# B and C of a group in one accumulation group, and expert-weight splits over three steps

### Which function is being tuned?

```python
zxbcdt = x_t @ W_in
z = zxbcdt[:, :D_INNER]
xBC = zxbcdt[:, D_INNER:D_INNER + CONV_CH]
dt = zxbcdt[:, D_INNER + CONV_CH:]
xBC = jax.nn.silu(xBC * w_last + conv_b)
...
y = jnp.einsum('bhpn,bn->bhp', h, Cm) + D[None, :, None] * x
...
h = jax.nn.gelu(jnp.einsum('td,edf->tef', xt, W1) + b1, approximate=False)
out = jnp.einsum('tef,efd->ted', h, W2) + b2
```

### What does the change do?

B and C of a group come from five matmuls with 128 output rows (B in rows 0 to 63, C in rows 64 to 127 of one bank) instead of ten with 64. One tanh works on 128x384; the gate is two operations of 64x384, the first of which writes C down to partitions 0 to 63. The bank that this leaves free (5) is given to the second transpose of y, which no longer waits for the gates of the group; the third, in bank 4, does. The split of one expert goes over three steps: ScalarE's W1 parts; then ScalarE's W2 high part and VectorE's W1 parts; then VectorE's W2 low part. So the splits run from step 3 to step 29. ScalarE's and VectorE's loops over steps 22 to 27 are unrolled, and `c_ready`, for which the loads of the common expert's columns wait, is given in step 30 instead of step 28.

```diff
-        BC = [ar.take(2 * GT * P, D_STATE).rearrange("p (a t) -> p a t", a=2) for _ in range(2)]
-        Bs, Cs = [[b[:, a] for b in BC] for a in range(2)]
+        BC = [ar.take(2 * GT * P).rearrange("p (a t) -> p a t", a=2) for _ in range(2)]
+        Bs, Cs = [[b[0:D_STATE, a] for b in BC] for a in range(2)]
...
-        T2_BANK = (6, 4, 5)
+        T2_BANK = (6, 5, 4)
...
+        EMB_NEEDED = 17
+        SPLIT_END = 3 * EXPERTS + 3
...
+        def part_of(group, part):
 
             n = group.n
-            return n // 2 - 2 if isinstance(n, int) and 4 <= n < SPLIT_END and n % 2 == 0 else None
-
-        def low_of(group):
-
-            n = group.n
-            return n // 2 - 2 if isinstance(n, int) and 4 <= n < SPLIT_END and n % 2 == 1 else None
+            return (n - 3) // 3 if isinstance(n, int) and 3 <= n < SPLIT_END and (n - 3) % 3 == part else None
...
         # SyncE
-                e = low_of(group)
+                e = part_of(group, 2)
                 if e is not None and e + 1 < EXPERTS:
                     sp.wait_ge(cv_hi, e + 1)
                     sp.wait_ge(cv_lo, e + 1)
-            for n in range(-1, SPLIT_END):
+            for n in range(-1, EMB_NEEDED):
                 step(Group(n // 2, n % 2))
 
             sp.wait_ge(pad_zeroed, 32)
...
         # ScalarE
-                        act.activation(BC[par], ps[0:D_STATE, b:b + 2, 0:384], ACT.Tanh, scale=inv_in[0:D_STATE, 0:1]).then_inc(th_done, 1)
+                        act.activation(BC[par][:, 0], ps[:, b, 0:384], ACT.Tanh, scale=inv_in[:, 0:1]).then_inc(th_done, 1)
...
-                e = high_of(group)
+                e, e2 = part_of(group, 0), part_of(group, 1)
                 if e is not None:
                     act.wait_ge(ld_stage, 64 * (EXPERTS + e + 1))
                     act.wait_ge(sc_v, SC_ALL)
...
                     act.activation(W1A[:, e, :], stage[:, 0:D_FF], ACT.Identity, scale=scale[:, 2:3])
-                    act.activation(W1D[:, e, :], stage[:, D_FF:2 * D_FF], ACT.Identity, scale=scale[:, 2:3])
+                    act.activation(W1D[:, e, :], stage[:, D_FF:2 * D_FF], ACT.Identity, scale=scale[:, 2:3]).then_inc(cv_first, 1)
...
-                if e is not None:
-                    act.activation(W2hi[:, e].rearrange("p c d -> p (c d)"), stage[:, 2 * D_FF:STAGE], ACT.Identity, scale=scale[:, 3:4]).then_inc(cv_hi, 1)
-
-            pipeline(act, step, loop0=SPLIT_END, last=FIRST_LAST)
+                if e2 is not None:
+                    act.activation(W2hi[:, e2].rearrange("p c d -> p (c d)"), stage[:, 2 * D_FF:STAGE], ACT.Identity, scale=scale[:, 3:4]).then_inc(cv_hi, 1)
+
+            for n in range(-1, FIRST_LAST):
+                step(Group(n // 2, n % 2))
...
         # VectorE
-                    n = P if q < 3 else D_STATE
-                    dst = zx[par][:, q] if q < 3 else BC[par]
-                    dve.scalar_tensor_tensor(dst, dst, 1.0, ps[0:n, b:b + 2, 0:384], ALU.add, ALU.mult).then_inc(silu_done, 1)
+                    if q < 3:
+                        dst = zx[par][:, q]
+                        dve.scalar_tensor_tensor(dst, dst, 1.0, ps[:, b:b + 2, 0:384], ALU.add, ALU.mult).then_inc(silu_done, 1)
+                    else:
+                        dve.scalar_tensor_tensor(Cs[par], BC[par][D_STATE:P, 0], 1.0, ps[D_STATE:P, b, 0:384], ALU.add, ALU.mult)
+                        dve.scalar_tensor_tensor(Bs[par], Bs[par], 1.0, ps[0:D_STATE, b, 0:384], ALU.add, ALU.mult).then_inc(silu_done, 1)
...
-                if isinstance(group.n, int) and group.n == LOOP1:
+                if isinstance(group.n, int) and group.n == GROUPS:
                     dve.wait_ge(cv_hi, EXPERTS)
                     dve.wait_ge(cv_lo, EXPERTS)
...
-                e = low_of(group)
+                e, e2 = part_of(group, 1), part_of(group, 2)
                 if e is not None:
-                    dve.wait_ge(cv_hi, e + 1)
+                    dve.wait_ge(cv_first, e + 1)
...
                     dve.scalar_tensor_tensor(W1B[:, e, :], stage[:, 0:D_FF], scale[:, 2:3], W1A[:, e, :], ALU.mult, ALU.subtract)
-                    dve.scalar_tensor_tensor(W2lo[:, e].rearrange("p c d -> p (c d)"), stage[:, 2 * D_FF:STAGE], scale[:, 3:4],
-                                             W2hi[:, e].rearrange("p c d -> p (c d)"), ALU.mult, ALU.subtract).then_inc(cv_lo, 1)
+                if e2 is not None:
+                    dve.wait_ge(cv_hi, e2 + 1)
+                    dve.scalar_tensor_tensor(W2lo[:, e2].rearrange("p c d -> p (c d)"), stage[:, 2 * D_FF:STAGE], scale[:, 3:4],
+                                             W2hi[:, e2].rearrange("p c d -> p (c d)"), ALU.mult, ALU.subtract).then_inc(cv_lo, 1)
...
-            pipeline(dve, step, loop0=SPLIT_END, last=FIRST_LAST)
+            for n in range(-1, FIRST_LAST):
+                step(Group(n // 2, n % 2))
...
         # TensorE
-                            for i in range(2):
-                                c0 = PROJ + i * D_STATE
-                                last = nc.tensor.matmul(ps[0:D_STATE, b + i, 0:384], W[0:n, c0:c0 + D_STATE], T[0:n].rearrange("p k t -> p (k t)"),
-                                                        start=m == 0, stop=m == 4)
+                            last = nc.tensor.matmul(ps[:, b, 0:384], W[0:n, PROJ:IN_W], T[0:n].rearrange("p k t -> p (k t)"),
+                                                    start=m == 0, stop=m == 4)
...
                     at_least(pe, y2_done, 3 * prv.n + max(k + 1, 2))
-                    if k == 1 and valid(group):
+                    if k == 2 and valid(group):
                         at_least(pe, silu_done, 4 * (group.n + 1))
```

More of the change, by code:

```diff
@@ L350, in build_kernel @@
         sc_b = sem("sc_b")
+        cv_first = sem("cv_first")
         cv_hi = sem("cv_hi")
@@ L501, in build_kernel @@
         LOOP0, LOOP1 = 8, 28
-        SPLIT_END = 2 * EXPERTS + 4
+        EMB_NEEDED = 17
+        SPLIT_END = 3 * EXPERTS + 3
         C_LOOP0, C_LOOP1 = 22, 28
@@ L520, in patch_pipeline @@
                     besides(n)
-        def high_of(group):
+        def part_of(group, part):
             n = group.n
-            return n // 2 - 2 if isinstance(n, int) and 4 <= n < SPLIT_END and n % 2 == 0 else None
-        def low_of(group):
-            n = group.n
-            return n // 2 - 2 if isinstance(n, int) and 4 <= n < SPLIT_END and n % 2 == 1 else None
+            return (n - 3) // 3 if isinstance(n, int) and 3 <= n < SPLIT_END and (n - 3) % 3 == part else None
         FIRST_LAST = GROUPS + 1
@@ L745, in common_step @@
                     load_c_rows(nxt)
-            for n in range(SPLIT_END, GROUPS):
+            for n in range(EMB_NEEDED, GROUPS):
                 step(Group(n // 2, n % 2))
```

### Where does the old version spend its time?

The page is one execution under the profiler, slowest core; times in us unless marked ns, Lnnn a source line. Parts: engine busy times, 40 slices in busy tenths (PEclk is TensorE's granted clock), DMA queues, the critical chain, the costliest instruction groups (busy, mean ns, idle before and its releaser), DMA issues.

```text
span 1374.4 us, 34385 instructions
## 1 busy us (share of the span) xinstructions
PE 1277.7 (93%) x11284; PEld 1077.8 (78%) x11284; DVE 1000.9 (73%) x2516; ACT 879.9 (64%) x1613; POOL 744.9 (54%) x843
## 2 busy tenths in 40 slices
PE   6985899999999999999969999999999999999996
PEld 5984677777777777777857777877788999999995
DVE  3865878888889988889835788865565666666663
ACT  2222568888888888888756556655555655666553
POOL 5002567777777777777630013302027888888883
PEclk9998999999999999999979999999999999999998
DMA  8985312433344331222323443445444333333330
GB/s 204 254 214 154 87 50 87 127 116 108 119 127 126 115 118 63 87 86 78 98 87 91 135 118 109 123 129 156 126 121 113 104 103 99 105 105 102 107 85 8
DMA packets 129717, 156.27 MB, mean 114 GB/s; under 512 B 13311, under 2 KB 109193, under 8 KB 129454
## 3 DMA queue, kind: packets, MB, share of 16 engines
q1 hardware_dynamic: 116480, 123.60, 30.9%
q0 software_dynamic: 13024, 30.96, 8.4%
q10 hardware_dynamic: 80, 0.00, 0.0%
HBM read 99.97 MB, written 57.04 MB: 114 GB/s over the span
## 4 chain that ended last, share of the span: by engine, by line
PE 54%; DVE 18%; issue 10%; DMA 7%; ACT 6%; SPq 2%; POOL 2%; DVEq 0%; POOLq 0%; ACTq 0%
PE ps L2014 11%; PE ps L1950 8%; PE ps L1795 4%; PE ps L2040 4%; PE ps L2042 4%; PE ps L2041 4%; PE ps L1817 3%; DMA w_all<-in_x_dram 3%; DVE arena L1345 3%; PE ps L1963 2%; PE ps L1965 2%; PE ps L1964 2%; PE ps L1829 2%; DMA arena<-in_L_ffn_W_dram 2%; PE ps L1799 2%
## 5 line engine op out<-in xcount | busy, mean ns | idle before, releaser
L1673 DVE SCALAR_TENSOR_TENSOR arena<-arena,g_scale 128x512 f16<-128x512 f32 x156 | 116.3, 747 | 122.1 <-ACT arena L1125 122.1
L1122 ACT ACTIVATE arena<-ps,inv_h 128x512 f32<-128x512 f32 x156 | 105.3, 675 | 133.1 <-PE ps L2014 133.1
L2014 PE MATMUL ps<-arena,w_all 128*128 128x256 f16 x1560 | 180.6, 272 | 1.1 <-DVE arena L1683 1.1
L920 POOL DMA_INDIRECT arena<-ffn_rows,arena x96 | 157.5, 1640 | 29.3 <-issue 29.0
L2014 PEld LDWEIGHTS ps<-arena,w_all 128*128 x1560 | 150.8, 97 | 20.2 <-issue 1.3
L1950 PE MATMUL ps<-arena,w_all 128*128 128x384 f16 (+1 forms) x900 | 157.2, 327 | 6.6 <-DMA arena<-n_cols 3.2
L2040 PE MATMUL ps<-w_all,arena 128*128 x624 | 153.5, 246 | 2.0 <-DVE arena L1698 1.7
L577 POOL TENSOR_TENSOR arena<-arena 128x768 f32<-128x768 f32 x60 | 130.1, 2189 | 46.1 <-DVE arena L1379 46.1
L1104 ACT ACTIVATE arena<-ps,inv_h 128x768 f32<-128x768 f32 (+1 forms) x90 | 79.9, 888 | 116.9 <-PE ps L1950 108.1
L2042 PE MATMUL ps<-w_all,arena 128*128 x624 | 153.5, 246 | 0.0
L2041 PE MATMUL ps<-w_all,arena 128*128 x624 | 153.5, 246 | 0.0
(11 more groups left out here) (295 smaller groups left out, 3326.4 us busy)
## 6 DMA issues: line engine op xcount, KB each, us to landing
ffn_rows<-arena SPq DMA_DIRECT2D x30, 579.0 KB, 3.5
arena<-in_txt_dram SPq DMA_DIRECT2D x128, 96.0 KB
arena<-in_L_ffn_W_dram SPq DMA_DIRECT2D x18, 576.0 KB, 5.8
w_all<-in_x_dram SPq DMA_DIRECT2D x16, 588.0 KB
n_cols<-arena SPq DMA_DIRECT2D x30, 288.0 KB, 3.3
arena<-n_cols SPq DMA_DIRECT2D x30, 288.0 KB, 3.0
out_dram<-arena SPq DMA_DIRECT2D x88, 96.0 KB
ffn_rows<-arena SPq DMA_DIRECT2D x29, 289.5 KB
```

The source lines that it names most:

```text
L920: pool.indirect_dma_start(tok_row[t.r][k], None, ffn_rows, bass.IndirectOffsetOnAxis(ap=row_ids[:, i:i + 1], axis=0), bounds_check=ROWS - ...
L2014: last = nc.tensor.matmul(o, W[0:n, bass.ds(e, 1), c * P:(c + 1) * P], r, start=m == 0, stop=m == 4)
```

### How long did it take before?

| what | value |
|---|---|
| median of 3 runs | 1382.58 us (1380.63 to 1383.24) |
| profiled execution, its own time | 1376.26 us |
| span of the profiled execution | 1374.4 us |
| TensorE matmul busy | 1277.7 us (93%), 11284 matmuls |
| VectorE busy | 1000.9 us (73%) |
| ScalarE busy | 879.9 us (64%) |
| GpSimd busy | 744.9 us (54%) |
| granted TensorE clock, mean | 0.98 of full speed |

### What did the forecast say?

TensorE was taken to bound the first stage; 15 us from saved matmuls plus 3 us of waits, less 2 us at the common expert's start, gave 16 us faster: 1366.5 us, range 1354 to 1379 us.

### Faster or slower?

Change in run time: -0.72%.

The changed kernel takes 1372.3 us (median of 4 runs, 1370.3 to 1372.6) where the kernel before takes 1381.6 us: a ratio of 0.9928 with a 95% interval of 0.9911 to 0.9945, so about 10 us faster. Timed again later it took 1368.9 us against 1380.0 us (medians); the ratio on record for it is again 0.9928 (0.9900 to 0.9956). Its profiled execution took 1372.51 us.

The account below looks back on a forecast made before the run.

Parts of the forecast that it names:

- 15 us of saved matmuls: First stage: five of ten B and C matmuls dropped per group, 24.7 us over 30 groups, about 60% reaching the end.
- 3 us of saved waits: First stage: the transpose of y in bank 5 no longer waits for the gate; counted as 3 us over the stage.
- TensorE sets the pace: First stage: TensorE, busy 113.6 of 120 us against VectorE 107.2 and ScalarE 103.5, was taken to set the pace.
- The price of the second gate: VectorE's gate of 0.94 us becomes two operations of some 0.57 us each, 0.2 us more per group.
- nearly as tight: First stage: VectorE, idle 2.0 us per step of 18.54, becomes nearly as tight as TensorE with 0.82 us less.
- removes no work: First stage: spreading the splits only evens steps that already take about the same time mid-stage; no gain counted.
- The handover, 2 us forecast: Start of the common expert, now behind later splits and later column loads: 2 us lost.

### Why was the prediction right or wrong?

The forecast was 16 us faster (1366.5 us), and 10 us were measured (1372.3 us, and 1368.9 us later); the direction was right and the time within the range, but the reasons behind the sum were not. The 15 us of saved matmuls and 3 us of saved waits in the sum brought nothing to the stage on top of the spread splits, and 12.2 and 4.3 us that the sum left out took their place: that the time lies within the range is luck.

The numbers below are of the first stage, measured by itself. A step is the distance from one decay matmul of TensorE (the one of 128x288) to the next, the stage is 29 steps, and a light step is one of the shorter ones of its kernel; the handover is the time from the last decay matmul to the first matmul of the common expert.

**The main cause of the gain is the spread of the splits, with the loops written out, and not the saved matmuls.** A kernel with both of these and B and C as before took 521.4 us for the 29 steps of the stage, against 537.9 before and 522.0 to 522.1 with the whole change; it took 1366.6 us in all. Written-out loops alone gave 4.3 us of the stage, the spread on top of them 12.2 us, the merge on top of both nothing (0.6 us slower). The spread with the loops kept was not tried.

**The step that failed: that TensorE sets the pace, so that 60% of the 24.7 us of its 150 saved matmuls reach the end.** The price was right: a matmul of 384 columns starts 0.165 us after the last one whether it has 64 or 128 output rows, and TensorE is busy 21.7 us less. The share was wrong: in the changed kernel it is zero. With the five matmuls issued twice, which gives TensorE all of that time back, the stage took 522.2 us, the same. In the kernel before, with its splits as they were, the merge alone gave 2.0 us of the stage and a ratio of 0.9978 in the whole: there the matmuls of B and C are on the path in every other step. TensorE was read as the pace because it was busy 113.6 of 120 us; but the trace before was a mixture of steps of 18.41 and 19.26 us, whose path ran through the splits. Once the splits are spread, a light step takes 17.54 us with ten matmuls, all of it TensorE's own work. Take five matmuls and 0.82 us off that, and a second loop with less slack takes over. The chain of waits of the changed kernel in a light step (start, duration):

```profile
567.04 0.55 PE ps L1862 x3
567.59 1.64 PE ps L1799 x10
...
571.36 2.93 PE ps L1831 x18
...
575.57 1.65 PE ps L1799 x10
577.25 0.27 ACT arena L989
577.51 0.80 ACT arena L990
...
578.34 0.96 DVE arena L1343
...
582.33 0.56 DVE arena L1345
...
582.90 0.11 DVE arena L1346
...
583.54 0.47 DVE ps L1354
...
584.09 0.59 DVE arena L1363
...
584.72 0.55 PE ps L1862 x3
```

From one last transpose of y (567.04) to the next (584.72) it is 17.68 us, the light step. About 10.2 us of it are TensorE's (projections, decay, output projection, state product); then it runs over ScalarE's tanh (L990), VectorE's gate, softplus, the two gates of C and B (L1345, L1346) and y, back to TensorE's last transpose of y. The matmuls of B and C are not in it; the gates are. TensorE is busy 16.81 of the 17.68 us.

**The price of the second gate: right in size, wrong in place.** Forecast was 0.2 us per group. From the start of the one gate of 64x768 to the start of y's first operation (L1353, in the changed kernel L1354) it was 0.95 us; from the start of the first of the two gates of 64x384 it is 1.13 us. In the changed kernel, and the line that ends the stretch in the kernel before, whose gate starts at 573.97 us:

```profile
582.33 0.56 DVE L1345 SCALAR_TENSOR_TENSOR arena<-arena,ps 64x384 f32<-64x384 f32 x1
583.46 0.55 DVE L1354 TENSOR_TENSOR ps<-ps,arena 128x384 f32<-128x384 f32 x1
```

```profile
574.92 0.55 DVE L1353 TENSOR_TENSOR ps<-ps,arena 128x384 f32<-128x384 f32 x1
```

That is 0.18 us more, as forecast. But the gates stand in the loop that sets the step, where the forecast only made VectorE "nearly as tight": with the gate of C left out a light step fell from 17.68 to 17.35 us and the stage by 12.6 us. Two short operations pay twice what an operation costs apart from its elements. The Trainium skill, "VectorE: DVE Perf Modes", section "The TRN2 errata", says of the latency of SBUF between instructions that "a single large tile pays it once; many small tiles pay it per-tile". The trace agrees in the sum, with one of the two operands here in PSUM: 0.94 us for 768 columns, 0.56 and 0.55 us for 384 each.

**That spreading "removes no work" and so brings nothing: wrong, and the largest miss.** The work is the same, its place is not. In the pair of steps that split an expert before, the path went over 2.2 us of VectorE's splits (L1490 and what follows it) ahead of the decay (L1379), and in the other step over ScalarE's (L1072, L1082). The chain of waits of the kernel before:

```profile
465.69 0.93 DVE w_all L1490
...
467.86 0.46 DVE arena L1379
...
476.40 1.74 PE ps L1799 x10
...
481.45 0.93 ACT w_all L1072
...
484.82 1.24 ACT w_all L1082
...
486.39 0.47 DVE arena L1379
```

Against a light step of 17.54 us a pair of 18.41 and 19.26 us costs 2.6 us per expert; the three steps of the kernel with the spread and without the merge cost 1.1 us per expert (17.54, 17.54, 18.6), since two of the three hide theirs. For nine experts this is 13.5 us, worked out, and 12.2 us measured.

**The loops written out: seen in the diff, missing from the sum.** Written out alone, ScalarE's and VectorE's loops over steps 22 to 27 gave 4.4 us in steps 22 to 28. Most of it is one race. In the loop VectorE's product of 128x768 starts 0.58 us after its decay, written out 0.49 us; GpSimd's starts after 0.54 us in steps 23, 25 and 27. Where GpSimd is first, VectorE's product takes 2.58 us instead of 0.96, and these three steps take 18.8 instead of 17.54 us. Why VectorE is 0.09 us later in the loop, the traces don't show.

**Waits of y on the gate, 3 us forecast for the transpose that moved to bank 5.** The second transpose no longer waits for the gate, but the product of B and C, right behind it, does (1.6 us in 120 us in the changed kernel's second trace, where the transpose had waited 1.5 us), and the third transpose waits for y itself (1.9 us). The wait moved; this term was not tried by itself, and with the whole merge worth nothing it cannot have brought 3 us.

**The handover, 2 us forecast, was 2.2 to 3.0 us.** The last split (1.40 us) and the setting of the ones that the common expert needs (0.79 us) now stand ahead of the last decay and product on VectorE, and TensorE waits for them. The timeline of VectorE in the changed kernel:

```profile
676.90 1.40 DVE L1494 SCALAR_TENSOR_TENSOR w_all<-arena,scale,w_all 128x1152 f16<-128x1152 f32 x1
678.51 0.79 DVE L1371 MEMSET arena<- 2x384 f16 x2 [0.21 <-DVE w_all L1494]
679.33 0.46 DVE L1380 TENSOR_TENSOR arena<-ps,arena 128x288 f32<-128x288 f32 x1
```

and TensorE's next line is the product that waited for them:

```profile
680.83 1.55 PE L1819 MATMUL ps<-arena 128*128 128x64 f32 x12 [1.68 <-DVE arena L574]
```

This wait is 1.7 of the 3.0 us. In this trace the granted clock is 0.50 for 13.7 us from 684.2 us on, where the trace before has 10.2 us of it; that makes the transposes behind the product 0.5 us longer. Splitting the last expert one step earlier made the handover 21.8 us again and the two steps before it 2.3 us longer: that place is not free either.

**What is missing to 13 us: granted clock.** 15.8 us in the stage less 2 to 3 us at the handover leave about 13 us, and 10 us were measured. The trace of the changed kernel is only 4.0 us shorter than the one before (1370.4 and 1374.4 us), since its stage began at 153.4 us and not at 147.3 us, with the same code up to there but for B and C of the first groups. The windows view up to the first decay matmul, before and changed, has TensorE's mean granted clock in its third column from the end:

```profile
0.00:147.25 147.25, 107.73 (x696) 97.37 (x697) 90.61 (x158) 38.35 (x58) 28.68 (x61) 0.93 0.76 197
```

```profile
0.00:153.40 153.40, 111.11 (x691) 99.30 (x692) 90.11 (x159) 37.94 (x58) 29.04 (x61) 0.89 0.73 189
```

The clock has two levels, and it stood at the lower one for 20.4 us before and for 32.4 us in the changed kernel; half of the 12.0 us between them is 6.0 us, and the stage began 6.1 us later. The kernel before with its loops written out has the very same code up to there, and it began the stage at 151.9 us with 30.2 us at the lower level. In all seven other traces it stood there for 27.3 to 33.1 us, and the stage began at 150.9 to 154.1 us: each within 0.6 us of the same sum. So the trace before, whose execution took 1376.3 us where the others of that kernel took 1377.3 us or more, is one with little time at the lower level, and most of this difference is not the change's. Over whole executions the mean granted clock was 0.973 to 0.981 in the 20 of the kernel before with a clock on record and 0.971 to 0.975 in the eight of the changed kernel, some 11 us more at the lower level: at most 5 us, an estimate, and enough for the missing 3. Whether the change brings that about, no run shows.

### What carries over to other kernels?

An engine at 95% busy need not set the pace: look at single steps, not at the mean. Where steps of one pipeline differ (18.4 and 19.3 us), the surplus over the shortest is what the uneven work costs, and spreading it gains more than removing matmuls. Before taking work off the busiest engine, measure the slack of the next loop: repeat the work that the change would remove, or take an operation out of the other loop; here the first cost 0 us and the second gave 12.6 us. Two operations in place of one on a loop over several engines cost time even where they save it on another engine. Where VectorE and GpSimd start together on the same result, look at who is first: a start 0.05 us later made an operation of 0.96 us last 2.58. And before a difference of some us between two traces is put down to a change, compare the time at the lower granted clock.

### What was not expected of the hardware?

Of two products of 128x768 in float32 that VectorE and GpSimd begin 0.05 us apart, the one that starts second lasts longer: VectorE's 2.58 us instead of 0.96 behind GpSimd's 1.81, GpSimd's 2.60 instead of 1.81 behind VectorE's 0.96. The order came out the other way in three steps of VectorE's loop, for 0.09 us in its start. The loop's turn as such showed no cost of that size: TensorE and GpSimd turn their own loops over steps 8 to 27 in every one of these kernels, and with only these left the light steps, even and odd, are equal (17.54 us).

The time that TensorE's granted clock stood at its lower level accounts for 6 us between two traces ahead of the stage, where the code is nearly the same: 20.4 and 32.4 us at the lower level, 147.3 and 153.4 us until the stage.
